# Order of the u products, the transposes and their copies in a gather-and-interact kernel

### What does this kernel compute?

```python
e = stack([tbl_n[ids[:, n]] for n in range(26)], axis=1)        # gathered rows, 2048 x 26 x 64
x = layer_norm(dense @ Wd.T, gd, bd)
y = layer_norm(einsum('bnd,ed->bne', e, Ws), gs, bs)
y = einsum('bne,pn->bep', y, Wsi)
y = swapaxes(layer_norm(y, gsi, bsi), 1, 2)
T = concatenate([x[:, None, :], y], axis=1)                     # 33 vectors of 128
Z = einsum('bnd,bmd->bnm', T, T)[:, TRIL_I, TRIL_J]
out = layer_norm(Z @ Wl.T, gl, bl) * (arange(512) < 384)
h = concatenate([out, dense], axis=1)
h = maximum(h @ W_top1 + b_top1, 0)
h = maximum(h @ W_top2 + b_top2, 0)
return h @ W_top3
```

### Which lines change?

In a slot, TensorE issues the u products of unit u+1 before it waits for the gathered rows of unit u+2 and transposes them. ScalarE copies those u products and takes the root of y's variance before it copies the turned rows.

```diff
@@ tensor engine, body(i, par) @@
                     y_mm(u, s % 2)
                     if y_first(i, s):
                         z_mm(u - 1, (s - 1) % 2)
+                    if not (at_end(i) and s == SLOTS - 1):
+                        u_mm(u + 1, (s + 1) % 4)
                     if ahead:
                         v, h = (s + 2) % 4, (s + 2) // 4
                         pe.wait_ge(gathered[h % 2][v], (i + 1 + h // 2) * 16 * (GROUPS[v][1] - GROUPS[v][0]))
                         transposes(u + 2, h % 2, v)
-                    if not (at_end(i) and s == SLOTS - 1):
-                        u_mm(u + 1, (s + 1) % 4)
@@ scalar engine, body(i, par) @@
                     y_square(u)
                     if y_first(i, s):
                         z_copy(u - 1, (s - 1) // BLK_SLOTS % 2, (s - 1) % BLK_SLOTS)
-                    if not (at_end(i) and s >= 6):
-                        turn_copy(u + 2, (s + 2) % 4)
                     if not (at_end(i) and s == SLOTS - 1):
                         u_copy_f(u + 1, 1 - s % 2)
                     y_std_f(u)
+                    if not (at_end(i) and s >= 6):
+                        turn_copy(u + 2, (s + 2) % 4)
```

### What does the profiler show before the change?

How to read it: one execution, slowest core, us unless ns; L and a number is a source line. 1 busy time by engine, 2 the same in 40 slices (tenths; PEclk the granted TensorE clock), 3 DMA queues, 4 the chain that set the end, 5 groups by cost and what they waited for, 6 DMA issues and landing times.

```text
span 571.2 us, 18231 instructions
## 1 busy us (share of the span) xinstructions
PE 515.0 (90%) x7507; PEld 395.2 (69%) x7507; DVE 357.5 (63%) x585; ACT 302.8 (53%) x709; POOL 396.4 (69%) x420
## 2 busy tenths in 40 slices
PE   0688988999999999989878999999998998999988
PEld 0565465777777777857666777777777785877776
DVE  6667568676757676656553767676657665666721
ACT  1346655656556464645443555556555463556543
POOL 4777777777777777777777777777777777777000
PEclk9798999999999999999897999999999998999999
DMA  7521331222323141413223122222323141322120
GB/s 225 182 64 29 74 97 25 73 56 68 59 57 72 28 98 29 99 29 88 40 62 67 28 79 48 76 53 66 60 51 76 29 99 29 81 44 69 35 62 2
DMA packets 51750, 37.25 MB, mean 65 GB/s; under 512 B 32529, under 2 KB 41553, under 8 KB 51409
## 3 DMA queue, kind: packets, MB, share of 16 engines
q1 hardware_dynamic: 37825, 22.25, 14.0%
q0 software_dynamic: 13312, 13.66, 12.3%
q10 hardware_dynamic: 529, 0.14, 0.1%
HBM read 27.09 MB, written 8.92 MB: 63 GB/s over the span
## 4 chain that ended last, share of the span: by engine, by line
POOL 35%; PE 33%; issue 14%; DVE 9%; ACT 4%; DMA 3%; ACTq 0%; DVEq 0%
POOL rows L445 35%; PE head_ps L565 5%; PE u_ps L497 5%; PE y_ps L514 3%; PE front_ps L473 3%; PE z_ps L525 3%; DVE y_sum L1012 3%; DMA rows<-in_table,idx_all 2%; ACT y_sq L790 2%; PE y_ps L511 2%; PE head_ps L538 2%; DVE items L1019 2%; PE front_ps L465 1%; PE head_ps L539 1%; PE head_ps L542 1%
## 5 line engine op out<-in xcount | busy, mean ns | idle before, releaser
L445 POOL DMA_INDIRECT rows<-in_table,idx_all x416 | 396.2, 952 | 131.7 <-issue 125.6
L1012 DVE TENSOR_REDUCE y_sum<-y_sq 128x32 f32<-128x1024 f32 x64 | 78.0, 1219 | 85.7 <-ACT y_sq L790 84.2
L497 PE MATMUL u_ps<-pat,rows_n 128*64 128x192 f32 (+4 forms) x1024 | 84.5, 309 | 7.0 <-DVE rows_n L1005 7.0
L773 ACT ACTIVATE row_std<-row_var,eps_sb 128x8 f32<-128x8 f32 (+1 forms) x64 | 19.2, 300 | 128.7 <-DVE row_var L995 125.1
L497 PEld LDWEIGHTS u_ps<-pat,rows_n 128*64 128x64 f32 x1024 | 71.3, 142 | 18.6 <-issue 9.7
L1019 DVE TENSOR_TENSOR items<-y_ps,y_inv 128x1024 f32<-128x1024 f32 x64 | 78.4, 1224 | 2.2
L790 ACT ACTIVATE y_sq<-y_ps 128x1024 f32<-128x1024 f32 x64 | 65.5, 1023 | 26.4 <-PE y_ps L514 26.1
L465 PEld LDWEIGHTS front_ps<-eye_sb,rows 128*128 128x128 f32 x208 | 22.5, 145 | 65.4 <-issue 39.0
L514 PE MATMUL y_ps<-u_sb,ws_g 64*128 64x512 f32 x256 | 66.8, 595 | 0.0
L473 PE MATMUL front_ps<-gram,rows_t 128*128 128x128 f32 x416 | 59.7, 284 | 1.8 <-ACT rows_t L767 1.8
L525 PEld LDWEIGHTS z_ps<-items 128*32 128x32 f32 x4096 | 45.7, 110 | 20.9 <-DVE items L1019 7.7
(11 more groups left out here) (144 smaller groups left out, 677.3 us busy)
## 6 DMA issues: line engine op xcount, KB each, us to landing
spill<-pair_mem SPq DMA_DIRECT2D x16, 544.0 KB
rows<-in_table,idx_all POOLq DMA_INDIRECT x416
dense_mem<-in_dense SPq DMA_DIRECT2D x4, 512.0 KB, 4.8
dense_sb<-in_dense SPq DMA_DIRECT2D x32, 64.0 KB
head_mem<-in_wl SPq DMA_DIRECT2D x1, 1280.0 KB
w_sb<-in_w SPq DMA_DIRECT2D x1, 1280.0 KB
packed<-spill SPq DMA_DIRECT2D x32, 30.0 KB
packed<-spill SPq DMA_DIRECT2D x16, 54.0 KB
```

What stands on the lines that cost most here:

```text
L445: pool.indirect_dma_start(rows[h][:, t, :], None, table, bass.IndirectOffsetOnAxis(ap=idx_all[:, at:at + 1], axis=0)).then_inc(gathered[h] ...
L497: ins = nc.tensor.matmul(u_ps[64 * x:64 * x + 64, (lo - b0) * PROJ:(hi - b0) * PROJ], rows_n[:, ch * CHUNK_TILES + t, :], pat[:, t, lo - t ...
L1012: V.tensor_reduce(out=y_sum[:], in_=y_sq[:], axis=AX, op=ALU.add).then_inc(y_summed, 1)
```

### How long did it take before?

| | |
|---|---|
| median of 3 runs | 574.32 us |
| the profiled execution: time, span | 573.02 us, 571.2 us |
| busy: PE, PEld, DVE, ACT, POOL | 515.0, 395.2, 357.5, 302.8, 396.4 us |
| chain that ended last, by engine | POOL 35%, PE 33%, issue 14%, DVE 9%, ACT 4%, DMA 3% |
| PE waits for gathered rows, 100 to 210 us | none |
| PE waits for gathered rows, 210 to 535 us | 12.4 us in 7 waits |
| granted TensorE clock, mean | 0.976 |

### What was predicted before the run?

TensorE was to set the pace until it caught up with GpSimd's gathers, which then bound the kernel; after the last wait -1.25 + 1.0 + 0.5 gave about +0.3 us, perhaps with some lag left: 575.0 us, between 572.6 and 578.6.

### Faster or slower?

About level: a run takes 0.32% more time than it did.

The changed kernel takes 575.11 us (median of 22 runs, 571.99 to 578.64); the kernel before takes 573.61 us beside it. The ratio is 1.0032 with a 95% interval of 1.0019 to 1.0046: 1.5 us by the medians. The profiled execution has a span of 572.8 us against 571.2 us, and the mean granted clock is 0.985 against 0.976.

The account below looks back on a forecast made before the run.

Parts of the forecast that it names:

- this step: TensorE against the gathers: it starts late, gains 0.8 us a block instead of 2.5, needs nearly all remaining blocks to catch up.
- The price of a block: TensorE's block: about 1.0 us lost in the last slot, 0.5 in the first, 0.2 where scaled rows come late; near 31.8 us.
- The wait of the Gram products: Block's last slot: the copy stands behind y's root, so Gram products start near 165.3 instead of 164.06 us; 1.0 us taken.
- the sum after the last wait for rows: End of the run, after TensorE's last wait for gathered rows: -1.25 + 1.0 + 0.5, about +0.3 us.
- a rest of the lag: End of the run: part of TensorE's lag behind the gathers, some 7 us at 102 us, may be left; no size given.
- The way to a faster end: End of the run: lag gone in time, last slots hide the copy, 1.25 us and a shorter tail remain; 572.5 us.

### Why was the prediction right in time and direction, and where its sum was not?

Forecast were 575.0 us, between 572.6 and 578.6, most likely within half a per cent of the kernel before; measured were 575.11 us and a ratio of 1.0032.

**The main cause.** ScalarE's copy of the turned rows now stands behind y's root, which waits for VectorE's sum. TensorE's Gram products wait for that copy, 19.9 us between 100 and 535 us, and a block takes TensorE 31.2 us instead of 30.1. With the copy moved back ahead of the root, and nothing else, a block took 30.0 us and the kernel 571.20 against 572.95 us of the kernel before. With ScalarE's reordering alone, TensorE left as it was, a block took 31.3 us. The Trainium skill, page "PSUM — Partial Sum Buffer", section "Engine vs sequencer instructions", calls ScalarE's queue strictly first in, first out. The trace agrees, since the copy started at 169.34 us, behind the root's start at 169.11 us, though its transposes were done at 168.42 us.

**Why 20 us show up as 1.5.** A gather is issued every 1.247 us (519.79 to 527.27 us for six), 32.4 us for the 26 of a block, and that is slower than TensorE in either kernel. With the gathers reduced to four a block, the two kernels differ by 20.0 us, 550.56 and 570.56 us. With all gathers the kernel before gives away nearly all of its lead. Seven of its steps from one unit to the next hold a wait for rows, and together they are about 17 us longer than seven such steps without one (8.9 us each). Of that 12.4 us are the waits, and most of the rest lies behind two of them, of 2.36 and 2.51 us, where the granted clock was 0.62 for 3.2 us and 0.52 for 3.5 us. The prediction had this step right in kind: TensorE starts late, the change lets it gain on the gathers more slowly, and the question is whether it catches up.

**The price of a block was too high.** The forecast was 1.7 us: 1.0 in the last slot, 0.5 in the first, 0.2 where scaled rows come late. Measured were 1.1 us. From one sum of squares to the next the last slot's step grew by 0.65 us (7.62 to 8.27), the first slot's by 0.3 (6.9 to 7.2) and that into the last slot by 0.4 (8.9 to 9.3), and the second slot's shrank by 0.2 (6.6 to 6.4). The wait of the Gram products is as forecast in kind; in the first slot it is about 0.3 us, where 0.5 had been taken.

**Two delays were left out.** The first lies at the start. The changed kernel is 2.6 us further behind at unit 7 than the kernel before, and its u products wait openly for their scaled rows, 13.6 us before 100 us instead of 6.6. That the one makes the other is not shown: with ScalarE's reordering alone these waits are 6.5 us, and that kernel is 3.0 us behind at unit 7 all the same. The second lies in the middle, where both kernels stand still between units 31 and 32. The block there takes the changed kernel 38.1 us, 6.9 more than the others. In the kernel before the pause takes the place of waits for rows, of which it has none between 280 and 410 us; the changed kernel has no such waits to give up.

**The step that failed** is the sum after the last wait for rows: 1.25 us gained, because the u products fill that wait, against 1.0 us lost in the last slot and 0.5 us in the first behind it, about +0.3 us. It took for granted that TensorE catches up with the gathers before the end. By the forecast's own figures, 7 us behind and 0.8 us gained a block, it would have done so after some nine of the thirteen blocks left. It did not. From unit 7 to unit 59 the changed kernel needs 413.4 us and the gathers 13 × 32.4 = 421.2, so that it gains 7.8 us on them. It had been some 10 us behind: the kernel before 7.7 us (from unit 7 to its first wait, at unit 23, it takes 122.0 us and the gathers 129.7), and the changed kernel 2.6 us more. So there was no last wait to fill. The last awaited transposes, first in the kernel before and then in the changed one:

```profile
508.12 0.66 PE L465 MATMUL front_ps<-eye_sb,rows 128*128 128x128 f32 x4 [1.08 <-DMA rows<-in_table,idx_all]
```

```profile
509.90 0.66 PE L465 MATMUL front_ps<-eye_sb,rows 128*128 128x128 f32 x4
```

The kernel before waits there for 1.08 us and is 0.7 us ahead at the next sum of squares. The last slots, in which no wait can hide the longer steps, add 0.8, and that is the 1.5.

**What was luck.** The forecast of 575.0 us stood 0.7 us above the 574.32 us of three runs. Against the 573.61 us of 22 runs the change cost 1.5 us, so the two times agree to 0.1 us only because the three runs lay high. The remark that a rest of the lag may be left was right, but two errors went against each other under it: 0.6 us a block too much, and some 9 us of delays too little.

**The way to a faster end** that was named, a lag that is gone in time, needs the short block. With the copy of the turned rows put back ahead of the root the kernel had it, and took 571.20 us. How much of that gain comes from u products that fill the wait stays open: in its profiled execution the last awaited rows landed 1.6 us earlier than in the kernel before (506.46 and 508.07 us), and the matmuls behind that wait ran at a lower clock.

### What carries over to other kernels?

When work is moved out of the shadow of one wait, read for every item that moved which wait it now stands behind: here the u products were free to go first, but the copy that feeds another engine was put behind a root that waits for a third. Where two engines alternate as the bottleneck, work out the lead of the one on the other over the whole run, with the start and every standstill in it. A loss that the slower one hides today costs its full size as soon as that one is made faster, 20 us here.

### What did the runs show of the hardware?

Every kernel stands still once between units 31 and 32, where TensorE's loop over the passes turns (two turns of two passes each). In the changed kernel TensorE, ScalarE and VectorE all pause while GpSimd, whose list has no loop, goes on; the profile puts the idle time of ScalarE and VectorE down to TensorE's y products and what follows from them. TensorE's pause, and the stretch around it (span, busy us and instructions of PE, PEld, DVE, ACT, POOL, then granted clock, DMA share, GB/s):

```profile
303.78 0.79 PE L511 MATMUL y_ps<-wss_rows,ws_b 64*128 64x512 f32 x2 [5.18 <-issue]
```

```profile
298.00:304.00 6.00, 0.82 (x66) 0.73 (x59) 0.56 (x1) 0.99 (x3) 4.47 (x6) 0.81 0.44 123
304.00:308.00 4.00, 4.00 (x20) 2.43 (x22) 0.62 (x1) 1.02 (x1) 3.08 (x4) 0.50 0.34 65
```

The granted clock fell to 0.50 (1.2 GHz) after that pause. The pause is 4.5 us in the kernel before. What fills it was not tried. The Trainium skill, page "Advanced Engine Details and Errata", section "Control Flow Timing", gives about 51 ns for a branch and 108 ns for a compare with a branch. This pause is some fifty to a hundred times that, so the branch alone would not explain it.

With the copy of the turned rows put back ahead of the root, TensorE waited 2.03 us for the last block's rows, and the mean granted clock was 0.63 in the 2.6 us that followed:

```profile
506.40:509.00 2.60, 2.50 (x10) 1.59 (x11) 0.93 (x2) 1.07 (x3) 1.88 (x2) 0.63 0.12 25
```

That wait cost more than its length. The length of a wait does not tell this by itself. In the kernel before the clock stayed at 1.00 behind the wait of 1.08 us (508 to 511 us), fell to 0.62 behind one of 2.36 us that ended at 279.8 us, and stayed at 1.00 behind one of 2.55 us that ended at 247.45 us:

```profile
248.00:252.00 4.00, 4.00 (x34) 3.24 (x34) 1.58 (x2) 1.55 (x4) 3.09 (x4) 1.00 0.15 31
279.80:283.00 3.20, 3.20 (x23) 2.44 (x24) 0.00 (x0) 1.03 (x2) 2.53 (x3) 0.62 0.16 31
```

The 64 small z products of a slot took 0.77 us in every slot read of the kernels with few gathers (120 to 280 us), and 0.77 to 1.04 us in those with all of them. That fits the 0.2 to 0.4 us by which a block is shorter without the gathers; the reason was not tried.
